# Attention with one head on each half of the array's rows, and the causal mask moved to GpSimd

### What does this kernel compute?

```python
Q1, Q2 = (Q[..., :Dh], Q[..., Dh:])
K1, K2 = (K[..., :Dh], K[..., Dh:])
causal = jnp.tril(jnp.ones((N, N), bool))
A1 = jnp.einsum('bhqd,bhkd->bhqk', Q1, K1) * scaling
A2 = jnp.einsum('bhqd,bhkd->bhqk', Q2, K2) * scaling
A1 = jnp.where(causal, A1, neg_inf)
A2 = jnp.where(causal, A2, neg_inf)
attn = jax.nn.softmax(A1, axis=-1) - lam[None, :, None, None] * jax.nn.softmax(A2, axis=-1)
O = jnp.einsum('bhqk,bhkd->bhqd', attn, V)
```

### What was edited?

A head now has 48 rows (51 with the maxima) in one half of the array's 128 rows, and the other head of the pair has the other half; no query tile holds zeros. The two scores of a pair are issued one after the other into different PSUM banks. The transposed scores are no longer masked: after the exponentials, GpSimd zeroes the upper triangle of the diagonal block of all four heads of the slot, and P-V waits for that. A unit now has one head, or two of the same half, and its mask is two matmuls of 64 stationary rows for the whole unit. There are 12 units in a group where there were 11. All batches are unrolled with constant waits, and the work for batches beyond the last is left out. The maxima go into the query tile by four DMAs of three rows instead of three DMAs of one row.

```diff
-    HALF = TERMS * DH
-    ROWS = 2 * HALF
+    ROWS = TERMS * DH
+    PARTS = 3
+    SIDE = P // 2
...
-        per = {1: 4, 2: 2}.get(qt + 1, 1)
-        units += [(qt, list(range(i, i + per)), T // per) for i in range(0, 4, per)]
+        pairs = [[0, 1]] if qt < 2 else [[0], [1]]
+        units += [(qt, side, ps_) for ps_ in pairs for side in range(2)]
...
-        qs = sb("qs", [P, 2, maps, H // 2, 2, T], BF16)
+        qs = sb("qs", [P, 2, maps, H // 2, T], BF16)
...
+                def mask(gg, kt):
+
+                    slots4, q0 = slice(4 * (kt % 2), 4 * (kt % 2) + 4), start_q(kt)
+                    pool.wait_ge(prob_ready, 16 * gg + 4 * kt + 4)
+                    nc.gpsimd.affine_select(prob[:, slots4, q0:q0 + P], prob[:, slots4, q0:q0 + P], [[0, 4], [1, P]], ALU.is_ge,
+                                            no_prob, base=0, channel_multiplier=-1).then_inc(masked, 1)
...
                 def body(b, par):
                     for g, kt in slots:
-                        if (g, kt) == norm_at:
+                        if kt == 1 and G * b + g + 1 < G * NB:
+                            split_max(G * b + g + 1)
+                        if G * b + g < G * NB:
+                            mask(G * b + g, kt)
...
-                    nc.gpsimd.memset(qs[:, n].rearrange("p b c d e -> p (b c d e)").bitcast(F32), 0.0)
...
-                    pe.sem_inc(st.tick, 1)
-                    for k, i in enumerate(heads):
-                        c, pair, hp = head_of(g, i)
-                        out = s_psum[:, u % 2, k * pitch:k * pitch + W]
-                        last = mm(out, qs[0:ROWS, par, c, pair, hp, qt * P:(qt + 1) * P], ks[0:ROWS, par, c, pair, 0:W],
-                                  start=True, stop=True)
-                        last = mm(out[:, W - P:W], ident16[:, :], causal_q[:, :], start=False, stop=True,
+                    bank = s_psum[:, n % 2, 0:W * len(pairs)].rearrange("p (k w) -> p k w", w=W)
+                    for k, i in enumerate(pairs):
+                        mm(bank[:, k, :], qs[rows, par, c, pair + i, qt * P:(qt + 1) * P], ks[rows, par, c, pair + i, 0:W],
+                           start=(k == 0), stop=True, skip_group_check=True)
+                    for h in range(2):
+                        last = mm(bank[:, :, W - P + h * SIDE:W - P + (h + 1) * SIDE], later_q[half, h * P:(h + 1) * P],
+                                  over(later_q[half, 2 * P:2 * P + SIDE], len(pairs)), start=False, stop=True,
                                   skip_group_check=True)
                     last.then_inc(s_in_psum, 1)
...
-                    if not first:
-                        pe.wait_ge(prob_ready, n - 3)
-                        pe.sem_inc(st.tick, 1)
-                    out = sT_psum[:, i, q0:T]
-                    last = mm(out, ks[0:ROWS + 3, par, c, pair, kt * P:(kt + 1) * P], qs[0:ROWS + 3, par, c, pair, hp, q0:T],
-                              start=True, stop=True)
-                    last = mm(out[:, 0:P], ident16[:, :], causal_k[:, :], start=False, stop=True,
-                              skip_group_check=True)
-                    last.then_inc(sT_in_psum, 1)
+                    if n >= 4:
+                        pe.wait_ge(prob_ready, n - 2)
+                    for side in range(2):
+                        c, pair, _ = head_of(g, 2 * p + side)
+                        rows = side_rows(side, ROWS + PARTS)
+                        mm(sT_psum[:, 2 * p + side, q0:T], ks[rows, par, c, pair, kt * P:(kt + 1) * P],
+                           qs[rows, par, c, pair, q0:T], start=True, stop=True).then_inc(sT_in_psum, 1)
...
-                    pe.wait_ge(prob_ready, 16 * gg + 4 * kt + 4)
+                    pe.wait_ge(masked, 4 * gg + kt + 1)
...
-                two_batches(pe, NB // 2, body)
+                for b in range(NB):
+                    body(b)
```

More of the change, by code:

```diff
@@ L1137, in head_of, with side_rows @@
             return c, 2 * quad_no + i // 2, i % 2
+        def side_rows(side, n):
+            return slice(side * SIDE, side * SIDE + n)
         with nc.Block() as block:
@@ L1147, in write_tensor @@
                     sp.wait_ge(parts_ready, count + 1)
-                    for g in range(2):
-                        rows = parts[g * 64:(g + 1) * 64, k]
-                        to = scratch[par, c, 0 if q == "q" else 1, g].rearrange("t d (i n) -> (d i) t n", n=T)
+                    for side in range(2):
+                        rows = parts[side * 64:(side + 1) * 64, k]
+                        to = scratch[par, c, 0 if q == "q" else 1, side].rearrange("t d (i n) -> (d i) t n", n=T)
                         for t0, n in ((0, 3), (3, 2), (5, 1)):
@@ L1182, in load_x @@
[L1182 to L1186, removed]
-                    for g, kt in slots:
[L1188 to L1193, removed]
-                            sp.wait_ge(st.x_hat_ready, b + 2)
[L1195 to L1199, removed]
+                        for side in range(2):
+                            for to, q in ((qs, 0), (ks, 1)):
+                                sp.dma_start(to[side_rows(side, ROWS), par, c, :, :],
+                                             scratch[par, c, q, side].rearrange("t d (i n) -> (t d) i n", n=T))\
+                                    .then_inc(stack_loaded[par], 16)
@@ new lines, in store_max @@
+                def store_max(use, gg):
+                    b, g = divmod(gg, G)
+                    c, pair, _ = head_of(g, 0)
+                    wait_free(sp, use)
+                    for side in range(2):
+                        for i in range(2):
+                            m = (2 * side + i) * PARTS
+                            sp.dma_start(qs[side * SIDE + ROWS:side * SIDE + ROWS + PARTS, b % 2, c, pair + i, :],
+                                         maxT[m:m + PARTS, g % 2, :]).then_inc(max_stored[g % 2], 16)
@@ new lines, in load_x, with load_residual, body @@
+                def load_x(b):
+                    sp.dma_start(st.x_in[:, b % 2], src[b].rearrange("(j p) d -> p j d", p=P))\
+                        .then_inc(st.x_loaded[b % 2], 16)
+                def load_residual(b):
+                    if b >= 2:
+                        wait_free(sp, (b - 2, ("out", 0), None))
+                    sp.dma_start(x_res[:, b % 2], src[b].rearrange("(j p) d -> p j d", p=P))\
+                        .then_inc(res_loaded[b % 2], 16)
+                def body(b, par):
+                    for g, kt in slots:
+                        if (g, kt) == (1, 0) and b >= 1 and b + 1 < NB:
+                            load_residual(b + 1)
+                        if (g, kt) == (2, 0) and b + 3 < NB:
+                            sp.wait_ge(st.x_hat_ready, b + 2)
+                            load_x(b + 3)
+                        for s in mid_steps(b, (g, kt)):
+                            store_max((b, s, None), G * b + s[1])
+                        for s in end_steps(b, (g, kt)):
@@ L1221, in _ @@
                 for par in range(2):
[L1223 to L1231, removed]
+                    for side in range(2):
+                        m = side * SIDE + ROWS
+                        sp.dma_start(ks[m:m + PARTS, par].rearrange("s c i n -> s (c i) n"), w["minus_ones"])\
+                            .then_inc(fixed_rows, 16)
+                load_residual(0)
+                load_residual(1)
+                for s, n in lead:
+                    if s[0] == "maxima":
+                        store_max((None, s, n), s[1])
+                    elif s[0] == "project":
+                        write_tensor(NT * n + tensors.index(s[1]), s[1], n)
+                        if s[1] == tensors[-1]:
+                            if n == 0 and NB > 2:
                                 sp.wait_ge(st.x_hat_ready, 1)
-                                load_x(2, 0, 2)
-                            sp.wait_ge(cleared, 2 * n + 1)
+                                load_x(2)
                             load_stack(n, (NT // 2) * 96 * (n + 1))
[L1236 to L1240, removed]
-                for par in range(2):
[L1242 to L1247, removed]
+                for b in range(NB):
+                    body(b, b % 2)
+                for par in range(2):
+                    sp.wait_ge(st.x_out_free[par], 8 * NB)
             @block.gpsimd
@@ L1316, in _ @@
                 pool.wait_ge(lambda_step, 6)
-                for x, n in lead_order:
-                    if (x, n) == ("xT", 1):
+                for s, n in lead:
+                    if (s[0], n) == ("xT", 1):
                         st.norm_apply(pool, 1, 1)
                         clear(1)
-                    elif x == "maxima":
-                        split_max(n, n, NU * (n + 1) - 1)
-                    elif x[0] == "project":
-                        split_tensor(NT * n + tensors.index(x[1]), x[1], (None, (x, n)))
-                two_batches(pool, NB // 2, body)
+                    elif s[0] == "maxima":
```

(163 more changed lines are left out.)

292 lines of the change are left out of this document (128 added, 164 removed).

### What does the profiler show before the change?

The page is one execution under the profiler, slowest core; times in us unless marked ns, Lnnn a source line. Parts: engine busy times, 40 slices in busy tenths (PEclk is TensorE's granted clock), DMA queues, the critical chain, the costliest instruction groups (busy, mean ns, idle before and its releaser), DMA issues. The chain is left out here.

```text
span 2473.8 us, 39683 instructions
## 1 busy us (share of the span) xinstructions
PE 1779.9 (72%) x10236; PEld 979.0 (40%) x10236; DVE 1473.9 (60%) x2831; ACT 975.3 (39%) x2201; POOL 860.2 (35%) x860
## 2 busy tenths in 40 slices
PE   3391489989998998999349089997545454559998
PEld 3281145545554554555338034443212221224443
DVE  4021256656665665666402156664999999956666
ACT  1150146556664665656025044443111111124444
POOL 2404513323332332323230510111867777721110
PEclk9996579999999998999569589998555555569999
DMA  5123642442424334243512300001000000010000
GB/s 164 53 68 83 148 87 54 92 89 45 79 54 80 68 77 79 54 79 66 139 53 66 104 20 17 8 17 51 0 26 13 13 13 13 8 45 17 17 17 13
DMA packets 169333, 135.40 MB, mean 55 GB/s; under 512 B 15281, under 2 KB 162156, under 8 KB 167116
## 3 DMA queue, kind: packets, MB, share of 16 engines
q1 hardware_dynamic: 165080, 125.01, 22.0%
q0 software_dynamic: 4096, 8.40, 1.2%
HBM read 75.13 MB, written 57.41 MB: 54 GB/s over the span
## 5 line engine op out<-in xcount | busy, mean ns | idle before, releaser
L1540 DVE TENSOR_REDUCE s_row_max<-s_s_psum 128x1 f32<-128x384 f32 (+3 forms) x735 | 453.3, 639 | 223.0 <-PE s_s_psum L1345 212.3
L1469 ACT ACTIVATE s_prob<-s_sT_psum 128x512 f32<-128x512 f32 (+3 forms) x1040 | 398.4, 444 | 231.1 <-PE s_sT_psum L1359 223.2
L1343 PE MATMUL s_s_psum<-s_ks,s_qs 96*128 96x128 bf16 (+3 forms) x1070 | 293.5, 307 | 32.1 <-DMA s_ks<-s_stack 13.5
L1357 PE MATMUL s_sT_psum<-s_qs,s_ks 99*128 99x512 bf16 (+3 forms) x1040 | 293.0, 305 | 32.4 <-issue 25.2
L1359 PE MATMUL s_sT_psum<-causal_k,ident 128*128 128x128 bf16 x1040 | 221.3, 221 | 0.0
L1345 PE MATMUL s_s_psum<-causal_q,ident 128*128 128x128 bf16 x1070 | 212.3, 224 | 0.0
L194 POOL TENSOR_TENSOR s_var_eps<-s_mean_var,eps 128x4 f32<-128x4 f32 x37 | 7.4, 200 | 577.3 <-DVE s_mean_var L187 577.3
L1745 POOL TENSOR_TENSOR s_weighted<-s_prob,s_raw 128x2048 f32<-128x2048 f32 x33 | 180.3, 5465 | 66.8 <-ACT s_prob L1811 66.8
L1371 PE MATMUL s_pv_psum<-s_prob,s_va 128*32 128x512 f32 (+3 forms) x2072 | 197.0, 446 | 0.0
L1343 PEld LDWEIGHTS s_s_psum<-s_ks,s_qs 96*128 96x128 bf16 x1070 | 104.8, 99 | 193.7 <-issue 162.3
L743 PE MATMUL s_u_psum<-s_xT,s_w_up 128*128 128x512 f32 x328 | 170.6, 602 | 3.2 <-DVE s_gated L919 3.2
(11 more groups left out here) (201 smaller groups left out, 3374.1 us busy)
## 6 DMA issues: line engine op xcount, KB each, us to landing
s_stack<-s_parts SPq DMA_DIRECT2D x80, 192.0 KB, 2.8
s_qs<-s_stack SPq DMA_DIRECT2D x40, 384.0 KB, 9.5
s_ks<-s_stack SPq DMA_DIRECT2D x40, 384.0 KB, 10.9
s_stack<-s_parts SPq DMA_DIRECT2D x80, 128.0 KB, 2.8
s_x_in<-x_after SPq DMA_DIRECT2D x38, 256.0 KB, 2.9
s_w<-in_L_ffn_w SPq DMA_DIRECT2D x32, 256.0 KB
x_after<-s_x_out SPq DMA_DIRECT2D x24, 256.0 KB, 3.1
s_xs<-sorted_x SPq DMA_DIRECT2D x46, 128.0 KB, 2.1
```

The costliest lines, as they stand in the source:

```text
L1343: last = mm(out, qs[0:ROWS, par, c, pair, hp, qt * P:(qt + 1) * P], ks[0:ROWS, par, c, pair, 0:W], start=True, stop=True)
L1357: last = mm(out, ks[0:ROWS + 3, par, c, pair, kt * P:(kt + 1) * P], qs[0:ROWS + 3, par, c, pair, hp, q0:T], start=True, stop=True)
L1469: nc.scalar.activation(prob[:, (4 * kt + i) % 8, q0:T], sT_psum[:, i, q0:T], ACT.Exp, scale=SCALE)\
L1540: nc.vector.tensor_reduce(row_max[:, g % 2, 4 * qt + heads[0]:4 * qt + heads[-1] + 1], scores, AX.X, ALU.max)\
```

### What were the times without the change?

| | |
|---|---|
| time, median of 3 runs | 2477.66 us |
| span of the profiled execution | 2473.8 us |
| TensorE matmul busy | 1779.9 us (72%) |
| VectorE busy | 1473.9 us (60%) |
| ScalarE busy | 975.3 us (39%) |
| GpSimd busy | 860.2 us (35%) |

### What was expected?

The prediction took TensorE to set the attention stage. Overlapped heads and removed masks (130 us), register waits (55) and padding (20), less 15 for GpSimd's mask, gave 190 us saved: 2288 us, range 2180 to 2410.

### What happened to the run time?

The edit cost 4.4% of the run time.

The changed kernel took 2584.23 us (median of 4 runs, 2580.45 to 2591.34), the kernel before 2476.7 us beside it: a ratio of 1.044, 95% interval 1.0427 to 1.0453. It is 107.5 us slower.

What follows compares the result with a forecast made beforehand.

Steps and rivals of the forecast that it cites:

- GpSimd's mask: Attention, before P-V: GpSimd zeroes 4 x 128 columns a slot, estimated from a 1156 ns subtraction; 15 us taken off the gain.
- slots of 3.38 us: Attention stage: 888 transposed scores, four to a slot, were read as 222 slots of this length.
- Heads side by side: Transposed scores: a pair's two heads run together on the array's halves, four scores falling from 0.55 to 0.28 us.
- The masks: Transposed scores on TensorE: four masks of 0.06 us a slot removed, 0.24 us a slot, 60 us in all.
- the register waits: Unrolling removes issue idle: 25.2 us ahead of 512-column scores and 30 us ahead of the maxima's weights, 55 together.
- the padding: The padded last group and the cleared query buffer dropped: perhaps 20 us saved.
- The rival of the prediction: Attention: a mask near 3 us makes GpSimd about 4 us a slot, ending near 2620 us; chance of slower 0.10.

### Why was the prediction wrong?

**The main cause.** The forecast was 2288 us, 190 us faster; measured were 2584.2, slower than the 2410 at the end of the range. Two costs of about the same size, which add to each other, turned a gain into 107.5 us of loss. GpSimd's mask, which zeroes the upper triangle behind the exponentials, stands in the order that TensorE waits for: with the mask left out alone, the kernel took 2480.2 us instead of 2584.2, 104.0 us less. And the heads on halves bring TensorE's clock down: with every score and unit on all rows again, units' masks included, the kernel took 2493.2 us, 91.0 less, and the clock of the attention stretch was 0.96 instead of 0.78. With both undone it took 2427.4. So against the kernel before, at 2477: the removed score masks, the unrolling and the dropped padding, with the rest of the change, win 50 us, GpSimd's mask costs 66 and the halves 53, each alone, and the two together cost 38 more.

**What bounds the kernel: right before the change, only in part after it.** The prediction took TensorE for the engine that sets the attention. It was busy for 762 of 831 us of it before; after, for 772 of 949, and stood idle for 177. The idle time is the subject of GpSimd's mask below. For the busy time, the prediction counted at a fixed clock. In the stretch the clock fell from 0.96 to 0.78, and the P-V matmuls of block 0, which the change does not touch, rose from 1.11 to 1.81 us a group (62.3 us for 56 groups, 90.7 for 50): some 45 us over 64 groups in this one form. This is the step that failed for the halves. (The slots of 3.38 us that the prediction read are too long: its stretch of 750 us ends 32 us behind the last score, and by the scores they took 3.24; its sum does not hang on it.)

**Heads side by side were to save 70 us (0.27 us in each of 256 slots): wrong in sign.** The overlap is real, two 512-column scores in the 0.39 us of one. But without GpSimd's mask, the halves made the kernel 53 us slower than the whole array (2480.2 against 2427.4), with the clock at 0.86. How much of it is the clock, and how much the turns of TensorE between half rows and whole rows, no run separates. The runs show that a turn is dear: with the mask put back on TensorE between half-row scores the kernel took 2770.6 us, and a mask held the array for 0.16 us instead of 0.06, both at a granted clock of 1.00.

**The masks, the register waits and the padding, once gone, were to save some 135 us (60 + 55 + 20): too large.** With the halves undone and GpSimd's mask left out, all three together, with the rest of the change, were worth 50 us (2427.4 against 2477.5; the ratio is 0.9799, 0.9783 to 0.9816). That kernel clears the query buffer again, so that part of the 20 us is not in the 50. TensorE's busy time in the attention did fall, from 762 to 682 us, but its idle time rose from 69 to 99.

**GpSimd's mask was to fit beside its other work and cost 15 us: the step that failed most.** Its busy time was even priced too high: one mask took 638 ns, not 1156, and GpSimd was busy for only 327 of 750 us. It costs by where it stands. The 15 us were for P-V, the product of the probabilities with V, waiting for the mask; that wait itself shows as 5.4 us in the whole attention. What the prediction left out is the work that waits behind the mask. The mask must wait for four exponentials; behind it, in GpSimd's order, stood the split of the next group's row maxima into bf16 parts, which TensorE needs for the transposes of these maxima, and the transposes stand ahead of P-V: 47.0 us of waits in 750, where there were 2.3 for another cause. With the whole array, the mask cost 65.8 us, and splitting the maxima ahead of it won 39.4 of them back. For the 26.4 that stayed, the trace points to squares that GpSimd computes for VectorE behind another mask: VectorE waited 26.6 us for them instead of 3.1, and TensorE 48.1 us for VectorE's row maxima instead of 23.2; no run tests that. On the halves the same swap won 33 (ratios 1.0296, 1.0237 to 1.0354, against 1.044) and the clock stayed at 0.77. The rival of the prediction named the right engine and the wrong mechanism: a mask of 3 us that would make GpSimd the busiest. That its 2620 us lie near the measured time is luck.

**How the two add.** The lower clock needs the halves: on the whole array, TensorE waited just as long for the maxima (52.5 us) and the clock stayed at 0.96. On the halves without GpSimd's mask, it was 0.86; with both, 0.78. The mask does not take it down through the wait for the maxima: with the split ahead of the mask that wait fell from 47.0 to 5.4 us, and the clock stayed at 0.77. On the halves the clock is low even where TensorE, by its records, hardly waits: with the mask put back on TensorE it was busy for 741 of 750 us, and the clock was 0.82. The Trainium skill, "TensorE: Matmul & The Clock Gate", section "HAM oscillation — how this bites in real kernels", has pauses between bursts of matmuls bring the clock down. These runs do not bear it out as the cause here: the 52.5 us of waits on the whole array left the clock at 0.96, and the 741 of 750 busy us on the halves came with 0.82. Turns between half and whole rows are not enough either: with only the units' masks left on half rows, the clock was 0.95. Four added whole-array matmuls a slot, which add turns of their own, did not raise it (0.78, 2647.4 us). Why the halves lower the clock, and why GpSimd's mask lowers it further on them, is not shown by these runs.

### What carries over to other kernels?

Price an operation that is moved to a lightly used engine by its place, not by its length: what it must wait for, and what stands behind it in that engine's order that the bounding engine needs. Put the work that others wait for ahead of the work that itself waits. Before packing matmuls onto parts of the array, ask for the clock and for how often TensorE must turn between part and whole rows: here the packed matmuls overlapped as wished and the kernel was still slower for them.

### What did the runs show of the hardware that was not expected?

- A turn of TensorE between matmuls on half and on whole rows costs about 0.1 us: a 128-column mask held the array for 0.16 us between half-row scores, for 0.06 between whole-row ones, at a granted clock of 1.00.
- The granted clock fell to 0.86 with heads on halves, to 0.78 with GpSimd's mask as well, and to 0.82 with TensorE busy for 741 of 750 us; it stayed at 0.96 on the whole array with GpSimd's mask and 52.5 us of waits for the maxima.
- GpSimd's zeroing of 4 x 128 columns on 128 partitions took 638 ns, its subtraction of as many elements 1155.
